# Counting repeats in the tail of the search, and slot weights from one product row, in a gated cross-attention and expert kernel

## The edit

It does four things. Repeats are counted by TensorE in the tail of the search, into one column for each tile, and ScalarE spreads them to 128 columns (`copies`). The weights of the slots then come as one row (a product of `copies` with `pick_s` over 384 slots, eight matmuls of full width) before the first maximum; ScalarE copies one partition of it out, and three small matmuls turn it into a column. The rows of unused slots, which were filled by an extra pair of matmuls with a matrix of its own, are now marked in the matrix of the last token tile. The copy of key block 1 goes from VectorE to ScalarE, and the waits for the key blocks are put before the jobs that read them. The diff, without the lines that only rename or drop a declaration:

```diff
@@ -195,7 +195,7 @@
         row_u = sba("row_u", [P, NT], U32)
         uses = sba("uses", [P, NT])
         n_slots = sba("n_slots", [P, 1])
-        copies = sba("copies", [P, NT, 2], F32R)
+        beyond = sba("beyond", [P, 1])
         weight_v = sba("weight_v", [P, NT])
         k_a = sba("k_a", [P, 2, P], F32R)
         rr = sba("rr", [P, 1])
...
@@ -209,6 +209,8 @@
         nm_lo = shared[0:H, TOK:2 * TOK]
         kd_a = shared[:, 2 * TOK:2 * TOK + HALF]
         k_all = shared[:, 2 * TOK + HALF:2 * TOK + HALF + NEAR]
+        copies = shared[:, 2 * TOK + HALF + NEAR:3 * TOK + HALF + NEAR].rearrange("p (t s) -> p t s", t=NT)
+        uses_row = x1[0:1].rearrange("p t d -> p (t d)")[:, 0:NEAR]
         chosen = kd_blk[:].bitcast(F32)[:, 0:2, 0:CHUNK]
         m_rows = [nc.dram_tensor(f"m_rows{i}", [P * NCH, CHUNK], F32) for i in range(SEARCHED)]
 
...
@@ -504,7 +506,7 @@
                         sp.wait_ge(s_rz, 1)
                         sp.dma_start(rw3_sb[:, :, 0:E], rW3.rearrange("(k p) n -> p k n", p=P)).then_inc(s_w, 16)
                         if T < NT:
-                            sp.wait_ge(s_us, T)
+                            sp.wait_ge(s_us, 1)
                         sp.dma_start(ew1_sb[:], eW1.rearrange("e c h -> c e h")).then_inc(s_w, 16)
                     if q == 1:
                         sp.dma_start(ew2_sb[:], eW2.rearrange("e (k p) c -> p e k c", p=P)).then_inc(s_w, 16)
...
@@ -565,6 +567,7 @@
 
             link(pool.iota(part_i[:], pattern=[[0, 1]], base=0, channel_multiplier=1))
             link(pool.tensor_copy(rr[:], part_i[:]))
+            link(pool.tensor_scalar(beyond[:], rr[:], 0.0, FAR, ALU.is_gt, ALU.mult))
             pool.tensor_scalar(first_row[:], rr[:], float(NCH), None, ALU.mult).then_inc(s_const, 1)
             for j in range(1, GH):
                 link(pool.tensor_scalar(ge[:, j:j + 1], rr[:], float(RS), -float(RS), ALU.is_ge, ALU.mult))
...
@@ -890,6 +893,9 @@
             def near_keys(T):
 
                 block2, n = slice(2 * RS, 3 * RS), T * P
+                act.wait_ge(s_cnt, 1)
+                act.activation(copies, ps[:, CN:CN + NT].unsqueeze(2).broadcast_to([P, NT, P]), ACT.Identity,
+                               bias=ones[:, 0:1]).then_inc(s_cp, 1)
                 act.wait_ge(s_rows, 1)
                 for t in range(T):
                     act.copy(memT[:, t * P:(t + 1) * P], ps[:, t * P:(t + 1) * P]).then_inc(s_mTs, 1)
...
@@ -901,9 +907,13 @@
                                ).then_inc(s_kda, 1)
                 act.wait_ge(s_kz, 2)
                 act.wait_ge(s_kdn, 1)
-                act.copy(k_blk[block2, 2, 0:n], k_dense[block2, 0:n]).then_inc(s_kb_act, 1)
+                for j in (1, 2):
+                    r = slice(RS * j, RS * (j + 1))
+                    act.copy(k_blk[r, j, 0:n], k_dense[r, 0:n]).then_inc(s_kb_act, 1)
                 act.wait_ge(s_kdd, 1)
                 act.copy(kd_blk[block2, 2, 0:n // 2], kd_dense[block2, 0:n // 2]).then_inc(s_kdb_act, 1)
+                act.wait_ge(s_us, 1)
+                act.copy(uses_row[:, 0:n], ps[0:1, 7 * HALF:7 * HALF + n]).then_inc(s_us, 1)
 
             def far_keys(T):
 
...
@@ -1198,17 +1208,23 @@
                                    0.0, ALU.is_equal, ALU.add, accum_out=hits_a[:, i:i + 1]))
             dve.wait_ge(s_rowc, NT)
             link(dve.tensor_tensor(own[:], id_row[:, i * P:(i + 1) * P], not_earlier[:], ALU.add))
-            link(dve.tensor_scalar(matches(i, i), own[:], idxf[:, i:i + 1], 0.0, ALU.is_equal, ALU.add,
-                                   accum_out=hits_b[:, i:i + 1]))
+            dve.tensor_scalar(matches(i, i), own[:], idxf[:, i:i + 1], 0.0, ALU.is_equal, ALU.add,
+                              accum_out=hits_b[:, i:i + 1]).then_inc(s_hits, 1)
+            dve.wait_ge(s_hits, NT)
             link(dve.tensor_scalar(first[:, i:i + 1], hits_b[:, i:i + 1], hits_a[:, i:i + 1], 0.0, ALU.add,
                                    ALU.is_equal))
             dve.tensor_tensor(seen_f[:, i + 1:i + 2], seen_f[:, i:i + 1], first[:, i:i + 1], ALU.add).then_inc(s_first, 1)
             dve.wait_ge(s_slot, EARLY + 1)
-            dve.tensor_copy(n_slots[:], ps[:, SL + NT - EARLY:SL + NT - EARLY + 1]).then_inc(s_idxc, 1)
+            dve.tensor_tensor(n_slots[:], ps[:, SL + NT - EARLY:SL + NT - EARLY + 1], beyond[:], ALU.add).then_inc(s_idxc, 1)
             slots_of_tokens(EARLY, NT, SL)
-            picks_of_tokens(EARLY, NT)
+            picks_of_tokens(EARLY, EARLY + 1)
+            n[0] += 1
+            dve.tensor_scalar(pick_s[:, i, :], iota1[:], slot[:, i:i + 1], None, ALU.is_equal).then_inc(s_dve, 1)
+            picks_of_tokens(EARLY + 1, NT - 1)
+            dve.wait_ge(s_dve, n[0])
             dve.wait_ge(s_idxc, 1)
-            dve.tensor_scalar(pick_s[:, NT, :], iota1[:], n_slots[:, 0:1], ident[:, 0:1], ALU.is_gt, ALU.mult).then_inc(s_pk, 1)
+            dve.scalar_tensor_tensor(out=pick_s[:, NT, :], in0=iota1[:], scalar=n_slots[:, 0:1], in1=pick_s[:, i, :].bitcast(F32),
+                                     op0=ALU.is_gt, op1=ALU.add).then_inc(s_pk, 1)
 
             def near_keys(T):
 
...
@@ -1220,13 +1236,7 @@
                 dve.scalar_tensor_tensor(out=k_dense[:, 0:n], in0=ps[:, 2 * HALF:2 * HALF + n], scalar=k_low[:, 0:1],
                                          in1=k_all[:, 0:n].bitcast(F32), op0=ALU.mult, op1=ALU.add).then_inc(s_kdn, 1)
                 dve.wait_ge(s_kdn, 1)
-                for j in range(2):
-                    r = slice(RS * j, RS * (j + 1))
-                    last = dve.tensor_copy(k_blk[r, j, 0:n], k_dense[r, 0:n])
-                last.then_inc(s_kb, 1)
-                dve.wait_ge(s_cnt, 1)
-                dve.tensor_scalar(copies[:].rearrange("p t k -> p (t k)"), ps[:, U0:U0 + 2 * NT], 1.0, None, ALU.add
-                                  ).then_inc(s_cp, 1)
+                dve.tensor_copy(k_blk[0:RS, 0, 0:n], k_dense[0:RS, 0:n]).then_inc(s_kb, 1)
                 dve.wait_ge(s_kda, 1)
                 dve.scalar_tensor_tensor(out=kd_dense[:, 0:hk], in0=ps[:, HALF:HALF + hk], scalar=k_low[:, 0:1],
                                          in1=kd_a[:, 0:hk].bitcast(F32), op0=ALU.mult, op1=ALU.add).then_inc(s_kdd, 1)
...
@@ -1344,15 +1354,13 @@
                 jobs, steps = max_jobs(T), NG * T
                 hu = 2 if T <= 4 else 1
 
-                def near_values(m):
-
-                    dve.wait_ge(s_us, T)
-                    dve.wait_ge(s_p1, m + 1)
+                def near_values():
+
+                    dve.wait_ge(s_vp, 2)
                     link(dve.tensor_copy(weight_v[:, 0:T],
-                                         ps[:, U0 + 16:U0 + 16 + 2 * T].rearrange("p (t k) -> p t k", k=2)[:, :, 0]))
-                    dve.wait_ge(s_vp, 1)
+                                         ps[:, U0:U0 + 2 * T].rearrange("p (t k) -> p t k", k=2)[:, :, 0]))
                     dve.tensor_copy(v_ext[:, 0:T, DH], weight_v[:, 0:T])
-                    dve.tensor_tensor(v_ext[:, 0:T, 0:DH], ps[:, U0 + 24:U0 + 24 + T * DH].rearrange("p (t d) -> p t d", t=T),
+                    dve.tensor_tensor(v_ext[:, 0:T, 0:DH], ps[:, U0 + 8:U0 + 8 + T * DH].rearrange("p (t d) -> p t d", t=T),
                                       weight_v[:, 0:T].unsqueeze(2).broadcast_to([P, T, DH]), ALU.mult).then_inc(s_vx, 1)
 
                 def max_job(m):
...
@@ -1381,8 +1389,8 @@
                                                  op0=ALU.mult, op1=ALU.subtract).then_inc(s_p1u, 1)
 
                 for m in jobs_at(T, -1):
-                    if T < NT and m == USES_BEFORE[T - 1]:
-                        near_values(m)
+                    if T < NT and m == 1:
+                        near_values()
                     max_job(m)
                 for period in range(1, NQ + 2):
                     for s in range(steps):
...
@@ -1714,26 +1722,41 @@
             pe.wait_ge(s_scu, NT * NCH)
             index_row(NT - 2)
 
-            def found_rows(i, col, last):
-
-                pe.wait_ge(s_pk, col + 1)
+            def found_rows(i, last):
+
+                pe.wait_ge(s_pk, i + 1)
                 for k, half in enumerate((row_hi, row_lo)):
-                    done = pe.matmul(bank(0), half[:, i, :], pick_s[:, col, :], start=(col == 0 and k == 0),
+                    done = pe.matmul(bank(0), half[:, i, :], pick_s[:, NT if last else i, :], start=(i == 0 and k == 0),
                                      stop=(last and k == 1))
                 return done
 
+            def count_repeats(i):
+
+                for t in range(i + 1):
+                    last = pe.matmul(ps[:, CN + t:CN + t + 1], matches(i, t), all_b[:, 0:1], start=False, stop=(i == NT - 1),
+                                     skip_group_check=True)
+                return last
+
             for i in range(EARLY):
                 pe.wait_ge(s_rlo, i + 1)
-                found_rows(i, i, False)
-            keep_clock(3, 11, all_b)
```

(63 more changed lines are left out.)

## What the kernel has to compute

```python
x = x + tanh(g_xattn[0]) * xattn(layernorm(x), ctx, Wq, Wkv, Wc)

def xattn(q, kv, Wq, Wkv, Wc):            # 16 heads of 8, one key and value head
    qp = einsum('bld,ed->ble', q, Wq)                     # 1024 x 128
    idx = argmax(einsum('bld,bmd->blm', qp, kv), axis=-1) # of 6404 rows
    mem = take_along_axis(kv, idx[..., None], axis=1)     # 1024 rows, many alike
    mk, mv = split(einsum('bld,ed->ble', mem, Wkv), 2, axis=-1)
    logits = einsum('bhld,bmd->bhlm', qh, mk) / sqrt(8)
    out = einsum('bhlm,bmd->bhld', softmax(logits), mv)
    return out.reshape(b, l, d) @ Wc.T

x = x + tanh(g_ffn[0]) * expert_ffn(layernorm(x))         # 8 experts, top 2
```

## Baseline

| | before |
|---|---|
| median of 3 runs | 321.77 us (318.12 to 322.28) |
| profiled execution, its own time | 316.75 us |
| its span in the profile | 315.0 us |
| TensorE busy (matmul) | 276.2 us, 88% |
| VectorE busy | 199.3 us, 63% |
| ScalarE busy | 159.7 us, 51% |
| GpSimd busy | 101.0 us, 32% |
| TensorE on the chain that ended last | 63% of the span |
| VectorE on that chain | 19% |
| mean granted clock of TensorE | 0.968 of full speed |

### Its profile

The page is one execution under the profiler, slowest core; times in us unless marked ns, Lnnn a source line. Parts: engine busy times, 40 slices in busy tenths (PEclk is TensorE's granted clock), DMA queues, the critical chain, the costliest instruction groups (busy, mean ns, idle before and its releaser), DMA issues.

```text
span 315.0 us, 5508 instructions
## 1 busy us (share of the span) xinstructions
PE 276.2 (88%) x1828; PEld 220.9 (70%) x1828; DVE 199.3 (63%) x703; ACT 159.7 (51%) x343; POOL 101.0 (32%) x194
## 2 busy tenths in 40 slices
PE   5899999999988676879999899799799998878992
PEld 2588999999977346768677676567477664367892
DVE  4585567767899867777878788602352576522346
ACT  1575554555544525447777575679633420056640
POOL 3884146676676721006500000100008000345400
PEclk9999999999999997958999999999999999799998
DMA  7823456666310000039081000010002100011142
GB/s 215 289 105 108 149 185 219 203 215 217 113 53 26 27 8 2 1 109 332 4 228 42 6 1 3 4 35 2 0 2 106 69 1 0 17 44 26 33 135 68
DMA packets 20973, 26.79 MB, mean 85 GB/s; under 512 B 2313, under 2 KB 17227, under 8 KB 20811
## 3 DMA queue, kind: packets, MB, share of 16 engines
q1 hardware_dynamic: 19060, 22.49, 21.2%
q0 software_dynamic: 1472, 3.73, 4.9%
q10 hardware_dynamic: 406, 0.16, 0.2%
HBM read 14.00 MB, written 12.24 MB: 83 GB/s over the span
## 4 chain that ended last, share of the span: by engine, by line
PE 63%; DVE 19%; ACT 6%; issue 5%; DMA 4%; POOL 1%; SPq 0%; DVEq 0%; ACTq 0%; POOLq 0%
PE ps L1867 7%; PE ps L1912 6%; PE ps L1695 6%; PE ps L1697 6%; PE ps L1696 6%; PE ps L1899 4%; DVE mx L1375 3%; PE ps L2065 3%; PE ps L2071 3%; PE ps L1758 3%; PE ps L1759 2%; DMA kv_nat<-in_ctx_dram 2%; PE ps L1764 2%; PE ps L1892 2%; PE ps L1597 2%
## 5 line engine op out<-in xcount | busy, mean ns | idle before, releaser
L1695 PE MATMUL ps<-shared,q_hi 128*128 128x400 f32 (+1 forms) x128 | 46.7, 364 | 1.9 <-DVE best L1142 1.0
L836 ACT ACTIVATE gain<-ps 128x400 f32<-128x400 f32 (+1 forms) x64 | 32.3, 505 | 30.9 <-PE ps L1697 30.5
L1375 DVE TENSOR_REDUCE mx<-ps 128x1 f32<-128x384 f32 x84 | 41.1, 548 | 10.3 <-PE ps L1899 10.1
L1142 DVE CUSTOM_DVE_ANT_0 kv_nat<-ps,gain 128x400 f32<-128x400 f32 (+1 forms) x64 | 36.4, 573 | 15.0 <-PE ps L1697 12.3
L1697 PE MATMUL ps<-shared,q_lo 128*128 128x400 f32 (+1 forms) x128 | 44.2, 345 | 0.0
L1696 PE MATMUL ps<-shared,q_hi 128*128 128x400 f32 (+1 forms) x128 | 44.2, 345 | 0.0
L980 ACT ACTIVATE kv_nat<-ps 128x512 f32<-128x512 f32 x72 | 39.5, 606 | 9.2 <-PE ps L1912 8.4
L1912 PE MATMUL ps<-q_rows,k_blk 128*128 128x256 f32 x192 | 40.2, 305 | 1.5 <-DVE mx L1366 1.1
L1912 PEld LDWEIGHTS ps<-q_rows,k_blk 128*128 128x128 f32 x192 | 32.6, 198 | 6.4 <-issue 4.9
L1899 PE MATMUL ps<-k_blk,q_rows 128*128 128x384 f32 x84 | 29.0, 375 | 1.5 <-DVE mx L1375 1.4
L728 POOL TENSOR_TENSOR rstd<-var_eps,minus_half 128x4 f32<-128x4 f32 x2 | 2.1, 1032 | 80.9 <-DVE var_eps L1408 80.9
(11 more groups left out here) (320 smaller groups left out, 575.4 us busy)
## 6 DMA issues: line engine op xcount, KB each, us to landing
m_rows<-kv_nat SPq DMA_DIRECT2D x48, 201.0 KB, 2.2
kv_nat<-in_ctx_dram SPq DMA_DIRECT2D x5, 640.0 KB, 9.7
ew_sb<-in_L_ffn_eW_dram SPq DMA_DIRECT2D x1, 2048.0 KB, 10.5
rw_sb<-in_L_ffn_rW_dram SPq DMA_DIRECT2D x1, 1024.0 KB, 5.9
home<-back SPq DMA_DIRECT2D x1, 1024.0 KB, 3.9
back<-home SPq DMA_DIRECT2D x2, 512.0 KB, 5.0
x_sb<-in_x_dram SPq DMA_DIRECT2D x2, 256.0 KB, 3.7
xn_rows<-xn SPq DMA_DIRECT2D x2, 256.0 KB, 2.3
```

What stands on the lines that cost most here:

```text
L836: act.activation(gain[:, m % 3, 0:end - start], ps[:, b:b + end - start], ACT.Relu).then_inc(s_rl, 1)
L1142: dve.tensor_tensor_reduce(out=m_all[b2][:, start:end], in0=ps[:, b:b + end - start], in1=gain[:, m % 3, 0:end - start], scale=1.0, scalar ...
L1375: dve.tensor_reduce(to, sc, AX.X, ALU.max).then_inc(s_p1u, 1)
L1695: pe.matmul(o, q_h, hi, start=True, stop=False)
```

## Expected

The prediction took the search's tail and the attention's opening as a serial stretch wholly on the chain, with TensorE bounding what follows: 0.8 + 2.0 + 0.6 = 3.4 us, 321.8 - 3.4 = 318.4 us, between 314.8 and 322.2 us 8 times in 10.

## Timing with the edit

Run time went down by 1.0%.

The kernel after takes 315.84 us (median of 20 runs, 312.84 to 319.43), beside 321.38 us (median of 20, 315.83 to 326.80) for the kernel before, run beside it. The ratio is 0.9898, with a 95% interval of 0.9861 to 0.9935: about 1.0% or 3.3 us faster. The ratio is taken from each kernel's fast executions alone (those within 1.5% of its fastest), while the medians of all 20 lie 5.5 us, or 1.7%, apart. The profiled executions have spans of 315.0 and 311.0 us.

The account below looks back on a forecast made before the run.

Parts of the forecast that it names:

- Ahead of the opening: Tail of the search, before the attention's opening: TensorE's 2.71 us idle wait for the difference blocks shrinks, saving 0.8 us.
- one copy of a key block: Ahead of the opening: VectorE makes one key-block copy instead of two (0.93 us together), saving about 0.45 us.
- the scaling of the repeats: Ahead of the opening: VectorE no longer scales the repeats, saving 0.17 us.
- the dropped pair of row products: Ahead of the opening: leaving out this pair gives some 0.2 us more.
- The removed products: In the opening: small matmuls for uses and values leave the chain, about 3.6 us; VectorE limits next, so 2.0 counted.
- The clock at the entry: First microseconds of the opening: TensorE's clock, at 0.50 before, is granted in full after filled idle time, worth about 0.6 us.
- the later fall: Near the opening's end, 137 to 139 us: TensorE's second clock fall to 0.50, taken as unchanged.
- The way to the other side: In the opening: gaps make TensorE's clock fall sooner; ten more microseconds at half speed cost 5 us, ending about 323.5 us.

## Afterwards

### Why the prediction of 318.4 us, 1.1% less, was right in its sum and wrong in how it got there

The main cause of the gain is that the 24 small matmuls that summed the uses of the slots no longer stand between the jobs of the opening (the jobs of row maxima ahead of the first exponentials), together with a TensorE that now enters the opening at full clock. Three smaller ones, which turn the row of weights into a column, stand there in their place. In the kernel before with 21 of these 24 left out (its weights then come from one token tile only), the opening fell from 18.74 to 17.25 us and the total by 0.7% (interval 0.3 to 1.2%), in an execution with the clock as low as before (0.74 of full speed in the mean of the opening, 0.77 before). With eleven clock matmuls (matmuls whose result nothing uses) in the idle time ahead of the opening as well, it fell to 15.61 us, and the total by 1.0%; the changed kernel has 15.91 us and 1.0%. Each opening is that of one profiled execution, and one kernel's differed by 2.18 us between two; but the four openings with all 24 small matmuls took 18.00 to 20.22 us, and the four with none or three of them 15.61 to 17.25 us. Of the remaining gain, 0.87 us lie ahead of the opening and 0.50 us behind it.

**Ahead of the opening, 0.8 us forecast.** The traces show 0.87 us, but made up otherwise. The forecast was 0.6 us for one copy of a key block and the scaling of the repeats, and 0.2 us for the dropped pair of row products. From the gathered rows to the opening, 1.08 us went. With the copy alone put back on VectorE the whole stretch was 0.69 us longer again, so the copy is worth more than the 0.45 us that half of a pair's 0.93 us suggested: the next instruction began 0.96 us behind the start of two copies and 0.28 us behind the start of one. The scaling gave 0.20 us with the step to the next instruction (119.86 to 120.06 in the kernel before), and TensorE starts 0.15 us behind the last difference block instead of 0.32 us. The 0.32 us stood in every kernel that kept the old waits, at half and at full clock; that fewer waits stand there now is what changed, but it was not tried by itself. The dropped pair gave nothing: from the slot numbers to the gathered rows it took 3.20 us instead of 3.06, since the matrix that replaced the pair's is made in 0.94 us instead of 0.69, later than TensorE could use it. This step of the forecast failed.

**The removed products, 2.0 of 3.6 us forecast.** The forecast took the small products for the uses and for the values to hold 3.6 us of the chain, and counted 2.0 of it, since VectorE works off its queue behind them. Leaving out 21 of the 24 for the uses, with the clock of the opening no higher, shortened it by 1.49 us in one trace: less than they held on the chain, as forecast, and 0.5 us under the size. What was missed is that the products go with a lower clock. Over all executions, the mean granted clock of the whole kernel was 0.978 of full speed with the 21 left out, beside 0.968 before, and the profiled execution, at 0.968, was the lowest of its twelve. So the 1.49 us may be less than they are worth in most executions, but where in the kernel the others had more clock was not seen. It had full clock behind the opening, where the stretch to the first weighted sum went from 6.20 to 5.04 us.

**The clock at the entry, 0.6 us forecast as a term of its own, with the later fall unchanged.** This step failed. The clock is not a term that adds up. Clock matmuls alone brought it to full at the entry and gave openings of 18.00, 20.18 and 20.22 us in three executions, beside 18.74: no gain on the whole, because the clock fell later in the opening, once for 3.3 us and twice for ten. With the small products left out as well, they took 1.64 us off (17.25 to 15.61). Over all executions, the mean granted clock was 0.969 to 0.970 with clock matmuls alone, beside 0.968 and 0.964 before, and 0.984 with the 21 products left out as well; the changed kernel has 0.981. And the later fall was not unchanged: before it took 5.7 us of the opening and 4.5 us behind it, in the changed kernel 3.4 us and all behind the opening, and in two of the other kernels without the products in the opening there was none up to the first weighted sum.

Three executions entered the opening at full clock with the small products in it, and in all three the clock fell inside it; three entered at full clock without them or with three of them, and in none it fell there. One that entered at half clock with three of them left did fall again, 12.4 us into its opening, for 3.4 us. So a fall goes with the products together with the entry; why it falls was not tried, and when it falls differs between two executions of one kernel, 7.8 and 11.7 us into the opening.

In the execution whose clock fell at 129.2 us, TensorE's matmuls had never paused for more than 0.94 us at a time since the opening began, and had matmuls running for 6.71 of 7.78 us, among them the groups of 2 columns; the clock fell to half (from 2.4 to 1.2 GHz) all the same. The Trainium skill, page "TensorE: Matmul & The Clock Gate", section "A second HAM failure mode: psum-queue depth-cycling", tells of a kernel whose TensorE is briefly idle between groups of matmuls so often that its clock goes to and fro between the two levels. This case's trace agrees as far as the clock fell with short pauses only; but pauses alone don't tell the kernels apart, as the changed kernel's TensorE was idle for more of its opening and kept full clock through it.

**Why the sum held.** The two terms for the opening, 2.0 and 0.6 us, did not stand for two separate causes, but their sum of 2.6 us came near the 2.83 us that the opening gave. The 0.50 us behind it, from the shorter half clock there, was forecast as nothing, and 0.63 us were lost again in the rest of this execution, a part that differs by 2.05 us between traces. The measured ratio makes 3.3 us, beside 3.4 forecast. That terms with such errors met it is luck in part; the median itself, 315.84 us, lies 2.6 us below the 318.4.

**The way to the other side.** The forecast's strongest risk was that TensorE would have gaps in the opening without the small products, so that its clock would fall sooner. The opposite was seen: without them TensorE was busy for less of the opening (11.51 of 15.91 us, beside 15.18 of 18.74, where matmuls at half clock take longer), and its clock stayed full.

### What to carry to other kernels

Small matmuls (here 2 columns wide, 24 in three groups, about 1 us a group) that stand between the jobs of a stage are better done as a few wide ones in idle time ahead of it: here the stage took 15.6 to 17.3 us without them and 18.0 to 20.2 us with them. Don't add up the clock and the work as separate terms: fill idle time with useful or clock matmuls and look again whether the clock stays through the next stretch, since a full entry alone shortened the opening in one of three executions here and lengthened it in two. What it does to the total stays open: 0.8% more in one comparison and 0.6% less in two results of another. Where one kernel's clock falls at different times in different executions, one trace doesn't size it; take a second one before believing a difference under 2 us, and set the mean clock of all executions beside it.

### What the hardware showed that was not expected

- The same kernel, with eleven clock matmuls ahead of the opening, had its opening at 18.00 us in one execution and 20.18 us in another, with the clock's fall 11.7 and 7.8 us into it, for 3.3 and ten us.
- TensorE's clock fell in one execution behind 7.78 us of opening in which matmuls ran for 6.71 us, and stayed full in another through 15.91 us in which they ran for 11.51.
- Leaving out 21 matmuls of 2 columns raised the mean granted clock over all executions from 0.968 to 0.978 of full speed; eleven clock matmuls alone gave 0.970.
- A comparison of a row of indices with the number of slots, which multiplies by a value of each partition, took VectorE 0.69 us for 128x512; with an addition of a second tensor of that size it took 0.94 us.
- Two copies of 32x384 in a row took VectorE 0.93 us, one alone 0.35 us; the next instruction began 0.96 and 0.28 us behind their start.
- The search, nearly the same in all kernels, was 2.1 and 2.4 us longer than in the kernel before in two of eight profiled executions, where a gather was issued at 47.7 and 47.2 us instead of 44.8 to 45.5.
